# Attention stage of a fused graph network: the front of a batch split at its statistics over two half turns, two maxima per step, output statistics half a turn later

**Profile.** One profiled execution on the slowest core, in us unless ns is written; L12 is line 12 of the kernel. 1 busy time (PEld: TensorE's weight loads), 2 busy tenths in 40 slices (PEclk: granted clock), 3 DMA queues, 4 the chain that ended last, 5 costly groups with the idle time before them and its releaser, 6 DMA issues. The chain is left out here.

```text
span 1340.0 us, 17226 instructions
## 1 busy us (share of the span) xinstructions
PE 1112.6 (83%) x5950; PEld 937.6 (70%) x5950; DVE 723.4 (54%) x1553; ACT 545.7 (41%) x971; POOL 373.4 (28%) x326
## 2 busy tenths in 40 slices
PE   4878899999999999999998898579874577777772
PEld 3656778878878788788786787458732476677772
DVE  6425564564654645735537443265444477777781
ACT  6113342343333433433334330044262356666665
POOL 0010100121121301310203003080054177777784
PEclk8989999999999999999999999889987689888887
DMA  6100000010010100100100000020023100000001
GB/s 225 31 16 0 16 1 1 16 31 0 16 31 0 33 14 1 46 0 16 47 0 16 16 0 33 4 75 32 0 95 125 63 17 17 32 31 31 32 17 47
DMA packets 35972, 41.07 MB, mean 31 GB/s; under 512 B 1453, under 2 KB 29273, under 8 KB 35929
## 3 DMA queue, kind: packets, MB, share of 16 engines
q1 hardware_dynamic: 35842, 40.51, 9.0%
q10 hardware_dynamic: 86, 0.02, 0.0%
HBM read 27.94 MB, written 8.39 MB: 27 GB/s over the span
## 5 line engine op out<-in xcount | busy, mean ns | idle before, releaser
L701 ACT ACTIVATE gate<-PS,cols 128x256 f32<-128x256 f32 (+2 forms) x312 | 155.2, 565 | 206.6 <-PE PS L91 195.4
L1533 PE MATMUL PS<-HW,v 128*128 128x129 f32 (+1 forms) x1024 | 136.8, 294 | 21.2 <-ACT ATT L1375 14.7
L1533 PEld LDWEIGHTS PS<-HW,v 128*128 128x128 f32 x1024 | 130.9, 209 | 25.6 <-issue 19.0
L1453 POOL TENSOR_TENSOR v<-v,PENT 128x1024 f32<-128x1024 f32 x64 | 135.7, 2132 | 45.0 <-DVE v L1479 44.7
L89 PE MATMUL PS<-XSh,WIh 128*128 128x256 f32 (+2 forms) x312 | 116.1, 372 | 17.0 <-DVE XSl L746 13.5
L89 PE MATMUL PS<-ATh,N0h 128*128 128x512 f32 x320 | 126.5, 395 | 3.2 <-DVE N0l L783 2.4
L90 PE MATMUL PS<-ATl,N0h 128*128 128x512 f32 x320 | 125.5, 392 | 0.0
L91 PE MATMUL PS<-ATh,N0l 128*128 128x512 f32 x320 | 125.4, 392 | 0.0
L89 PE MATMUL PS<-ATh,N1h 128*128 128x512 f32 x256 | 106.2, 415 | 12.7 <-DVE N1l L783 12.7
L756 DVE TENSOR_TENSOR IG<-gate 128x256 f32<-128x256 f32 (+2 forms) x48 | 23.9, 499 | 171.0 <-ACT gate L701 171.0
L496 POOL TENSOR_SCALAR VE<-MV 128x8 f32<-128x8 f32 x16 | 6.2, 387 | 390.0 <-DVE MV L438 390.0
(11 more groups left out here) (240 smaller groups left out, 2446.7 us busy)
## 6 DMA issues: line engine op xcount, KB each, us to landing
NAT<-in_adj_dram SPq DMA_DIRECT2D x8, 512.0 KB, 7.4
XL<-in_x_dram SPq DMA_DIRECT2D x8, 512.0 KB, 3.9
XN<-in_x_dram SPq DMA_DIRECT2D x8, 512.0 KB, 3.7
x_dram<-Z SPq DMA_DIRECT2D x8, 512.0 KB, 3.0
XA<-x_dram SPq DMA_DIRECT2D x8, 512.0 KB, 3.1
XA<-X SPq DMA_DIRECT2D x8, 512.0 KB, 2.9
out_dram<-XO SPq DMA_DIRECT2D x8, 512.0 KB, 3.2
XL<-x_dram SPq DMA_DIRECT2D x4, 512.0 KB, 3.3
```

The lines of the kernel that those rows point to most:

```text
L701: nc.scalar.activation(gates[g][:, 0:n], PS[:, g, 0:n], ACT.Tanh if g == GATE_G else ACT.Sigmoid, bias=col(C_LSTM + 4 * (p - 1) + g)).then ...
L1453: nc.gpsimd.tensor_tensor(V[q % NV][:, :], V[q % NV][:, :], PENT[:, q, :], ALU.add).then_inc(m_ok.sem, 1)
L1533: mm = nc.tensor.matmul(att(t), V[j % NV][:, t * P:(t + 1) * P], wh(b, j), start=(j == 0 and t % 3 == 0), stop=(j == NT - 1), skip_group_c ...
```

**Starting point.**

| What | Number |
|---|---|
| median of 3 runs | 1347.58 us |
| profiled execution, span | 1342.13 us, 1340.0 us |
| span: PE, DVE, ACT, POOL busy | 83%, 54%, 41%, 28% |
| a middle turn (34 us from 1198): PE, DVE, ACT, POOL busy | 25.69, 25.13, 22.69, 24.90 us |
| its granted TensorE clock | 0.85 |
| first and last score tile start | 1071.1, 1303.3 us |
| of one: score, maximum, mask, exponential | 1269, 1214, 2131, 1142 ns |
| of one: ACT copy of F, DB; Z3; attention sums (two parts) | 585, 597; 1241; 811 + 393 ns |
| of one: HW copy (two parts), S12; transposes of half a batch | 804 + 374, 232 ns; 0.60 to 0.65 us |
| of one: statistics (8 tiles), aggregates (8), POOL root; half addition | 1.64, 0.64, 1.66; 0.69 us |

**Reference program.**

```python
x = _layernorm(x + L2(x, ...))       # third layer; its batch norm is applied here
# fourth layer: h is x
Wh = einsum('bnf,fo->bno', h, W)
s1, s2 = Wh @ a[:Fout, 0], Wh @ a[Fout:, 0]
e = s1[:, :, None] + s2[:, None, :]
e = where(e >= 0, e, 0.2 * e)
e = where(adj == 0, -inf, e)
h_prime = einsum('bij,bjo->bio', softmax(e, axis=-1), Wh)
x = _layernorm(x + h_prime)
```

**Patch.** The front of a batch is split in two at its statistics. The first part (g: Z3, two transposes, two additions, statistics) runs in steps 5 to 7 of a turn, three turns ahead of the scores; the second part (f: root, scaling, features, linear product, score columns) in steps 0 to 5 of the next. The maxima run two per step in steps 0 to 3, after the score of the step, where they were spread over steps 0 to 6; the linear product moves from step 6 to 4 and the score columns' transposes from 7 to 5. The row shifts move from step 6 to 4, the residual addition from step 7 to step 0 of the next turn, the output statistics from step 2 to 4 and the output scaling from 5 and 6 to 6 and 7. The loop has one turn less, and a written-out turn is added at each end. The operations and their shapes stay. The diff, cut to its core; bodies left out stand as before in the old step:

```diff
--- before.py
+++ after.py
@@ -1322,17 +1322,17 @@
 
             return column.broadcast_to([P, P])
 
-        def turns(eng, step, n=NT, last=B - 2):
-
-            def turn(i, stages="cmfko"):
-                for q in range(n):
+        def turns(eng, step):
+
+            def turn(i, stages="cmfgko"):
+                for q in range(NT):
                     step(q, *((i, plus, 1) if name in stages else None
-                              for name, plus in (("c", 0), ("m", 1), ("f", 2), ("k", -1), ("o", -2))))
-            for i, stages in ((-2, "f"), (-1, "mf"), (0, "cmf"), (1, "cmfk")):
+                              for name, plus in (("c", 0), ("m", 1), ("f", 2), ("g", 3), ("k", -1), ("o", -2))))
+            for i, stages in ((-3, "g"), (-2, "fg"), (-1, "mfg"), (0, "cmfg"), (1, "cmfgk")):
                 turn(i, stages)
-            with eng.Fori(2, last) as i:
+            with eng.Fori(2, B - 3) as i:
                 turn(i)
...
+                def features(f, h):
+                    x3t_pe.reach(act, f, h + 1)
+                    nc.scalar.activation(F3[:, h * HALF:(h + 1) * HALF], PS[:, PF, :], ACT.Copy).then_inc(f_ok.sem, 1)
...
+                def slopes(m, h):
+                    d_pe.reach(act, m, h + 1)
...
+                def normal(g):
+                    if later(g, 0):
+                        zt_pe.reach(act, ahead(g, -1), 2)
+                    settle(act)
+                    nc.scalar.activation(Z3[:, :], HW[:, index(g), 0:T], ACT.Identity, bias=bnp[:, 2, 4:5], scale=bnp[:, 2, 3:4]).then_inc(z_ok.sem, 1)
...
+                def linear(f, m):
+                    wh_pe.reach(act, f, 1)
...
+                    wh_ok.reach(act, f, 2)
+                    if m:
+                        small.reach(act, m, 6)
+                        d_pe.reach(act, m, 2)
+                    settle(act)
+                    nc.scalar.activation(S12[:, :, :], tiles_of(f)[:, :, D:D + 2].rearrange("p t s -> p s t"), ACT.Copy).then_inc(s12_ok.sem, 1)
...
+                def taken(k):
+                    att_pe.reach(act, k, NT)
+                    sum_ok.reach(act, ahead(k, -1), 1)
...
+                def divided(k, half):
+                    rec_ok.reach(act, k, 1)
...
+                def step(q, c, m, f, g, k, o):
+                    if f and q == 2:
+                        features(f, 1)
+                    if m and q == 3:
+                        slopes(m, 1)
+                    if f and q == 5:
+                        linear(f, m)
                     if q < 2 and k:
                         exps(k, NT - 2 + q)
                     if q >= 2 and c:
                         exps(c, q - 2)
+                    if f and q in (0, 1):
+                        front_norm.act_scale(act, f, 1, X3, X3, x3_ok.sem, q)
+                    if f and q == 1:
+                        features(f, 0)
+                    if m and q == 2:
+                        slopes(m, 0)
+                    if k and q == 3:
+                        taken(k)
                     if k and q in (4, 6):
+                        divided(k, (q - 4) // 2)
+                    if g and q == 5:
+                        normal(g)
+                    if o and q in (6, 7):
+                        if q == 6 and later(o, 0):
                             out_ok.reach(act, ahead(o, -1), 1)
                             settle(act)
-                        back_norm.act_scale(act, o, 1, XR, XO, res_ok.sem, q - 5)
+                        back_norm.act_scale(act, o, 1, XR, XO, res_ok.sem, q - 6)
...
@@ -1439,27 +1460,28 @@
                     nc.gpsimd.tensor_copy(SC[:, index(m)], SCN[:, :, :]).then_inc(sc_ok.sem, 1)
                     nc.gpsimd.tensor_tensor(SHF[:, :], TOP[:, :], LOW[:, :], ALU.subtract).then_inc(small.sem, 1)
                     small.reach(pool, m, 7)
-                    d_pe.reach(pool, m, 2)
+                    nc.gpsimd.tensor_copy(tiles_of(m)[:, :, D:D + 1], ones2[:, :, :]).then_inc(ones_ok.sem, 1)
...
+                def residual(o):
+                    xa_ok.reach(pool, o, 1)
+                    scaled_ok.reach(pool, o, 2)
...
+                    nc.gpsimd.tensor_tensor(XR[:, :, :], XA[:, index(o)], ATT[:, :, 0:D], ALU.add).then_inc(sum_ok.sem, 1)
+                def step(q, c, m, f, g, k, o):
+                    if f and q == 0:
                         front_norm.pool_rstd(pool, f, 1, shifts=True)
-                    if m and q == 6:
+                    if m and q == 4:
                         rows(m)
                     if c:
                         v_ok.reach(pool, c, q + 1)
                         nc.gpsimd.tensor_tensor(V[q % NV][:, :], V[q % NV][:, :], PENT[:, q, :], ALU.add).then_inc(m_ok.sem, 1)
-                    if o and q == 3:
+                    if o and q == 0:
+                        residual(o)
+                    if o and q == 5:
                         back_norm.pool_rstd(pool, o, 1, shifts=True)
-                    if k and q == 7:
...
 
-                MAXIMA = (0, 1, 2, 3, 5, 7, 8, 8, 8)
-
                 def scores(c, q):
                     att_pe.reach(dve, c, q - NV + 1)
...
-                    if MAXIMA[q + 1] > MAXIMA[q]:
-                        mx.reach(dve, m, MAXIMA[q])
-                        settle(dve)
-                    for t in range(MAXIMA[q], MAXIMA[q + 1]):
-                        nc.vector.tensor_tensor_reduce(JUNK[t - MAXIMA[q]][:, :], PENN[:, t, :], bank2(PS2), 1.0, 2 * BLOCKED,
+                    mx.reach(dve, m, 2 * q)
+                    settle(dve)
+                    for k in range(2):
+                        t = 2 * q + k
+                        nc.vector.tensor_tensor_reduce(JUNK[k][:, :], PENN[:, t, :], bank2(PS2), 1.0, 2 * BLOCKED,
...
+                    if h == 0:
+                        x3_in.reach(dve, g, 1)
+                        if later(g, 0):
+                            xa_ok.reach(dve, ahead(g, -1), 1)
+                            x3t_pe.reach(dve, ahead(g, -1), 2)
+                    zt_pe.reach(dve, g, h + 1)
+                    settle(dve)
+                    hs = slice(h * HALF, (h + 1) * HALF)
+                    nc.vector.tensor_tensor(flat(X3[:, :, :])[:, hs], flat(XA[:, index(g)])[:, hs], PS[:, PF, :], ALU.add).then_inc(y_ok.sem, 1)
+                def step(q, c, m, f, g, k, o):
                     if c:
                         scores(c, q)
+                    if m and q < 4:
+                        maxima(m, q)
+                    if k and q == 4:
+                        att_ok.reach(dve, k, 2)
+                        nc.vector.reciprocal(REC[:, :], ATT[:, :, D]).then_inc(rec_ok.sem, 1)
+                    if o and q == 4:
                         sum_ok.reach(dve, o, 1)
                         back_norm.dve_stats(dve, o, 1, XR)
                         back_norm.dve_eps(dve, o, 1)
-                    if k and q == 3:
-                        att_ok.reach(dve, k, 2)
-                        settle(dve)
-                        nc.vector.reciprocal(REC[:, :], ATT[:, :, D]).then_inc(rec_ok.sem, 1)
+                    if g and q in (5, 6):
+                        added(g, q - 5)
+                    if g and q == 7:
+                        y_ok.reach(dve, g, 2)
+                        front_norm.dve_stats(dve, g, 1, X3)
+                        front_norm.dve_eps(dve, g, 1)
...
+                def shifts(c):
+                    small.reach(pe, c, 7)
+                    if later(c, 0):
...
+                    transposes(PB, [along_free(SHF[:, t:t + 1]) for t in range(NT)]).then_inc(b_pe.sem, 1)
+
+                def features(f, m, h):
+                    x3_ok.reach(pe, f, h + 1)
+                    if h:
+                        f_ok.reach(pe, f, 1)
+                    elif later(f, 0):
+                        y_ok.reach(pe, f, 2)
+                    transposes(PF, [X3[:, t, :] for t in range(4 * h, 4 * h + 4)]).then_inc(x3t_pe.sem, 1)
+
+                def slopes(m, f, h):
+                    if h:
+                        d_ok.reach(pe, m, 1)
+                    elif f:
+                        f_ok.reach(pe, f, 2)
+                    transposes(PF, [along_free(S12[:, 0, t:t + 1]) for t in range(4 * h, 4 * h + 4)]).then_inc(d_pe.sem, 1)
...
+                def linear(f, m):
+                    f_ok.reach(pe, f, 2)
+                    if m:
+                        mx.reach(pe, m, NT)
+                        d_ok.reach(pe, m, 2)
...
+                def normal(g, f, h):
+                    if h:
+                        y_ok.reach(pe, g, 1)
+                    else:
+                        z_ok.reach(pe, g, 1)
+                        if f:
+                            wh_ok.reach(pe, f, 2)
+                    transposes(PF, [Z3[:, t * P:(t + 1) * P] for t in range(4 * h, 4 * h + 4)]).then_inc(zt_pe.sem, 1)
+
+                def step(q, c, m, f, g, k, o):
                     if c and q == 0:
+                        shifts(c)
+                    if m and q == 3:
```

(148 more changed lines are left out.)

**Predicted.** The front's ring, 32 to 34 us, was to bound a middle turn, VectorE waiting at its additions. Four middle turns give 1 us each, the last front turn 4, the tail 4, the fill loses 2: 10 us less, 1336 us, range 1312 to 1352.

**After the run.** Change in run time: +1.3%.

The changed kernel took 1364.76 us (median of 4 runs, 1362.67 to 1366.34) against 1345.58 us before: the ratio is 1.013, with a 95% interval of 1.0077 to 1.0184. It is slower by about 19 us. Its profiled execution has a span of 1361.8 us, 21.8 us more than the one before.

What follows compares the result with a forecast made beforehand.

Steps and rivals of the forecast that it cites:

- VectorE's 7 us wait for the next batch's scores: VectorE's one idle in a middle turn, 7.0 us, was to go; most of it was expected to become a new wait.
- A ring of 32 to 34 us in a middle turn: Front's serial chain through one turn and one PSUM bank: 32 to 34 us against 34.0; four middle turns give 1 us each.
- one sum ahead of the product: Ring term on TensorE: one sum, the product, its copy and score columns, counted together as 2.1 us.
- TensorE's slow clock as 1 to 2 us of the ring: TensorE, idle before the sums, would run them in 3.55 us and the product at 433 ns a matmul: 1 to 2 us more.
- The early turns: Turns ahead of the last one with a front; the sum counted four middle turns at 1 us of gain each.
- The last turn with a front: Turn whose front is followed by no next front; it was to give about 4 us.
- The fill, 2 us longer: Ahead of the first scores: the next front's additions and statistics come first, a loss of about 2 us.
- The last residual 4 us sooner: At the tail: the second division no longer stands behind a scaling, so the last residual, begun at 1325.3, comes 4 us sooner.
- The strongest way to the slower side: Ring with a cold TensorE in every piece: 36 us, five turns cost 10 us, 1353 us; slower by over 1% had 0.15.
- The rival that the late output part is what makes the turns long: Follow-up theory, no chance given: late output statistics hold VectorE and ScalarE in every turn and are the main loss.

**Why the prediction was wrong.**

The main cause: in the changed kernel the front of a batch is one serial ring through a turn (each of its pieces waits for the one before, and the next turn's front for its last), with the slopes' transposes and copies put into it behind the features. It lasts 35.0 us where a middle turn lasted 34.0, although the long wait ahead of the maxima is gone. With the slopes alone moved ahead, into the time in which the front waits for its root and scaling, a middle turn took 30.1 us, turns 0 to 5 (first score of the first batch to first score of the seventh) lost 26.2 us, and the kernel took 1338.88 us, faster than before (ratio 0.9931). So the ring eats the gain that the change makes possible. The profiled execution lost 21.8 us: 15.0 in the longer fill and tail (the stretches ahead of the first score tile and behind the last batch's first), 5.8 in the turns between, 1.0 ahead of the stage.

The forecast was a gain of 10 us, 31.8 us away. Of these, turns 1 to 4 have 11.1, the tail 10.5, the fill 6.5 and turn 5 0.7; the rest was not in the sum. The sum itself gives 1337.6 us from the median of 1347.58, not 1336, which is small beside this. Step by step:

- VectorE's 7 us wait for the next batch's scores would go, and a new wait of like size would come at the front's additions: right. The maxima wait for nothing, and the addition waits 7.19 us.
- A ring of 32 to 34 us in a middle turn, 1 us of gain each: wrong in sign, 2 us a turn off (35.0 us). The failed step is a mis-sized term of the ring, one sum ahead of the product. In program order there are two, and both run at a lower clock after a wait of 3.0 us: 5.31 us for the pair. With the product moved ahead of them a middle turn took 32.0 us and the kernel 1351.8.
- TensorE's slow clock as 1 to 2 us of the ring: too small. Two stretches run cold (at a granted clock below 1), the sums after the features' first transposes (3.48 us instead of 1.95) and the pair (5.31 instead of 3.83), 3.0 us together. With the slopes put early both were warm; with the slopes' own 2.5 us that would make 5.5, and 4.9 came. With unread transposes in TensorE's waits only the first group became warm, a middle turn fell by 1.2 us and the kernel took 1356.88 us, so less than half of the clock's share is shown by itself.
- The early turns: for turn 1 at most 1 us of gain was counted, and it went from 30.4 to 34.6 us. The ring already sets the pace there. The last turn with a front, which has no next front, was to give 4 us: 33.9 became 30.7.
- The fill, 2 us longer: it became 8.5. Two parts show in the two timelines. The second product starts 29.1 us after the first, where it was 25.4; with the slopes ahead of the features again it was 27.8, so 1.3 of the 3.6 are the place of the slopes. And from that product the first score tile starts after 13.2 us instead of 8.3: both additions and the statistics of the next front, 5.6 us from 1074.96 to 1080.57, now stand ahead of it on VectorE, where one maximum stood. Of the whole, moving the slopes gave 0.8 us back; the second part was not tried by itself.
- The last residual 4 us sooner, since the division no longer waits behind a scaling: wrong. It began 43.2 us after the last batch's first score, where it had been 36.4, and the tail became 6.5 us longer. What was left out is that the residual addition writes XR, the single buffer that the output scalings read, so it still follows both output scalings of the batch before. These now start later: the statistics of that batch stand behind the last batch's reciprocal on VectorE, and start at 1338.78, almost 5 us after their input was done at 1333.9. With the output part put back the tail shrank by 8.1 us, but the ring grew, and the kernel took 1373.65 us.
- The strongest way to the slower side, a ring of 36 us with TensorE cold in every piece, came nearest to the middle turns (35.0 us, with two stretches cold). Its 10 us of loss left out the two ends; added to the median before they make 1357.6 us, not the 1353 that was given. The rival that the late output part is what makes the turns long falls in the changed kernel (putting it back made the kernel slower, 1373.65 us), though in the old order moving it alone costs 17 us (1364.79 against 1347.89).

The split of the front and the pairing of the maxima were not run one without the other, so what each of them gives by itself stays open.

**What to carry to other kernels.**

When a wait is removed by moving work ahead, add up the ring that the moved work closes, instruction by instruction in program order, and look for members that could run in one of its latencies; here the slopes fitted into the root's wait and were worth 26 us. Work put into an engine's wait can be worth more than its own length when TensorE's clock also stays up: here 4.9 us a turn for 2.5 us of slopes. A deeper pipeline is paid at both ends: with only 8 batches the longer ends cost 15.0 us, where turns 0 to 5 cost 4.5.

**What the runs showed of the hardware.**

TensorE's clock fell after short waits. The windows of the changed kernel (us, busy of PE, PEld, DVE, ACT, POOL, then PEclk):

```profile
1183.40:1187.10 3.70, 3.70 (x20) 3.70 (x21) 3.70 (x8) 2.89 (x6) 3.70 (x3) 0.58 0.04 17
1187.70:1189.50 1.80, 1.80 (x18) 1.80 (x17) 1.80 (x4) 1.58 (x2) 1.39 (x2) 1.00 0.29 116
1194.60:1199.70 5.10, 5.10 (x32) 5.10 (x33) 4.81 (x20) 2.05 (x5) 3.50 (x9) 0.70 0.00 0
1199.70:1201.40 1.70, 1.70 (x17) 1.70 (x16) 0.39 (x1) 0.00 (x0) 1.23 (x1) 1.00 0.00 0
```

After waits of 4.24 and 2.96 us the granted clock was 0.58 and 0.70, which with the two levels of 1.2 and 2.4 GHz is a mean of parts at each, and in the stretch behind it was 1.00. The Trainium skill ("TensorE: Matmul & The Clock Gate", the part on the HAM clock gate) says that the throttled state is the default and activity releases it; the rows agree, as the clock rose to 1.00 while TensorE worked on. But the last wait alone doesn't tell it: with the slopes early, sums behind a wait of 2.04 us ran at 1.00, and with the unread transposes in TensorE's waits, sums behind one of 1.01 us, with two of 0.86 and 0.85 us among the transposes ahead of it, ran at 0.67.

One small operation of VectorE, VE (the addition of a constant to 8 variances a partition), takes 0.17 us when GpSimd is idle. When it starts in the middle of a GpSimd mask or residual it ends with that, within 0.05 us: 1.03 to 1.21 us in the changed kernel, 1.60 to 1.88 us with the residual put back ahead of the front's root, and 2.23 us once with the output part alone in the old order, where a second mask followed at once. In the changed kernel:

```profile
1178.96 0.17 DVE L479 TENSOR_SCALAR VE<-MV 128x8 f32<-128x8 f32 x1
...
1196.75 2.13 POOL L1480 TENSOR_TENSOR v<-v,PENT 128x1024 f32<-128x1024 f32 x1
...
1197.70 1.20 DVE L479 TENSOR_SCALAR VE<-MV 128x8 f32<-128x8 f32 x1
...
1313.20 8.40 POOL L1480 TENSOR_TENSOR v<-v,PENT 128x1024 f32<-128x1024 f32 x4
...
1317.72 0.20 DVE L1533 RECIPROCAL REC<-ATT 128x8 f32<-128x8 f32 x1 [7.47 <-ACT ATT L1398]
```

The mask ends at 1198.88 and the small operation at 1198.90. It is not the size that does it: the reciprocal, also on 8 values a partition, takes its 0.20 us in the middle of the four masks at 1317.72. VectorE's scores and maxima keep their 1.27 and 1.21 us beside the same masks.
